# Exp one group at a time, first loads of two stages issued a stage earlier, Silu after the gate matmuls

### Which function is being tuned?

```python
x = x + _layernorm(_L0_attn_ref(_layernorm(x), Wq, bq, Wk, bk, Wv, bv))
x = x + _layernorm(_L0_ffn_ref(_layernorm(x), w_gate, w_up, w_down))
# inside attention, for each query block and its key blocks:
#   softmax(q @ k.T / sqrt(64)) @ v
# inside the FFN (weights int / 127):
gate = jnp.einsum('bsd,hd->bsh', x, wg)
up = jnp.einsum('bsd,hd->bsh', x, wu)
return jnp.einsum('bsh,dh->bsd', jax.nn.silu(gate) * up, wd)
```

### What does the change do?

(1) The fused Exp is gone: every group has its own, and TensorE waits for the Exp of two groups before; the half of psS goes by the running number of the group. (2) qt_buf and kt_buf live from the projection stage on, and the loads of the first two head pairs are issued in that stage. (3) The first eight ctx transposes are issued in the attention stage, each pair of chunks once the spills that it reads have landed. (4) The gate matmuls signal by themselves, Silu waits for that signal, and the product waits for the up matmuls as well. (5) The buffers of q, k and ctx move in SBUF to live long enough. (6) VectorE's clearing waits for each group's Exp.

```diff
@@ _p1b, sync @@
+                if "qt_buf" in hold:
+                    for u in (0, 1):
+                        cnt = len([g for g in range(64)
+                                   if g % 2 == u % 2 and g <= 56 + u])
+                        sy.wait_ge((sm.s_qsp0, sm.s_qsp1)[u % 2], 16 * cnt)
+                        sy.wait_ge((sm.s_ksp0, sm.s_ksp1)[u % 2], 16 * cnt)
+                        sy.dma_start(hold["qt_buf"][:, (u % 2) * S:(u % 2 + 1) * S],
+                                     qkt_d[0, u, :, :]).then_inc(
+                            (sm.s_ql0, sm.s_ql1)[u % 2], 16)
...
@@ _p2, sync @@
-                for u in range(8):
-                    if u >= 2:
-                        sy.wait_ge(sm.s_spe, SGROUPS * (u - 1))
+                for u in range(2, 8):
...
+                    sy.wait_ge(sm.s_spe, SGROUPS * (u - 1))
...
+                for t in range(8):
+                    Ct = t // 4
+                    for h01, sems in ((0, (sm.s_cs00, sm.s_cs01)),
+                                      (1, (sm.s_cs10, sm.s_cs11))):
+                        for par in (0, 1):
+                            ncnt = (Ct - par) // 2 + 1 if Ct >= par else 0
+                            if 28 + ncnt > 0:
+                                sy.wait_ge(sems[par], 16 * (28 + ncnt))
+                    sy.dma_start_transpose(
+                        ctxb[:, (t % 8) * 1040:(t % 8 + 1) * 1040],
+                        ctxT_d[:, t * 128:(t + 1) * 128]).then_inc(s_ct[t % 8], 16)
@@ _p2, tensor @@
-                            if gi >= 2:
-                                te.wait_ge(sm.s_exp, u * SGROUPS + EXP_REACH[gi - 1])
...
-                        par = gi % 2
+                            te.wait_ge(sm.s_exp, gg - 1)
+                        par = gg % 2
@@ _p2, scalar @@
-                        if fuse:
-                            s.wait_ge(sm.s_spe, gg + 2)
-                            src_ap = psS[:].rearrange(
-                                "p (g b c) -> p b g c", g=2, b=2)[:, :, :, 0:w]
...
-                            s.activation(dst_ap, src_ap, AF.Exp).then_inc(sm.s_exp, 2)
-                            gi += 2
...
+                    for gi in range(SGROUPS):
...
+                        s.wait_ge(sm.s_spe, gg + 1)
+                        src_ap = psS[:, par * 1024:(par + 1) * 1024].rearrange(
+                            "p (b c) -> p b c", b=2)[:, :, 0:w]
+                        dst_ap = arenaB[:].rearrange("p (b c) -> p b c", b=2)[
+                            :, :, acol:acol + w]
+                        s.activation(dst_ap, src_ap, AF.Exp).then_inc(sm.s_exp, 1)
@@ _p2, vector @@
-                        v.wait_ge(sm.s_exp, u * SGROUPS + EXP_REACH[gi + 1])
+                        v.wait_ge(sm.s_exp, gg + 1)
@@ _p3a, sync: for t in range(NT) @@
                     if t >= 8:
                         sy.wait_ge(sm.s_v3a, t // 2 - 3)
                         sy.wait_ge(sm.s_v4a, t // 2 - 3)
-                    sy.dma_start_transpose(
-                        ctxb[:, (t % 8) * 1040:(t % 8 + 1) * 1040],
-                        ctxT_d[:, t * 128:(t + 1) * 128]).then_inc(s_ct[t % 8], 16)
+                        sy.dma_start_transpose(
+                            ctxb[:, (t % 8) * 1040:(t % 8 + 1) * 1040],
+                            ctxT_d[:, t * 128:(t + 1) * 128]).then_inc(s_ct[t % 8], 16)
@@ _p4, tensor, after the eight gate matmuls @@
+                        mm.then_inc(sm.s_sp30, 1)
@@ _p4, scalar @@
-                        s.wait_ge(sm.s_gu, ghc + 1)
+                        s.wait_ge(sm.s_sp30, ghc + 1)
@@ _p4, vector @@
                         v.wait_ge(sm.s_sg, ghc + 1)
+                        v.wait_ge(sm.s_gu, ghc + 1)
```

More of the change, by code:

```diff
@@ L98 @@
 MS_INC_PER_U = sum(1 for t in range(1, NP_) if MEMSETS[t])
[L100 to L115, removed]
-        if fuse:
-            fused_at.add(gi)
-            acc += 2
-            gi += 2
[L120 to L130, removed]
 def _v_plan():
@@ L337, in _p1b @@
         v_sb = hold["v_sb"]
+        qstage = hold.get("qstage")
+        kstage = hold.get("kstage")
+        if qstage is None:
+            qstage = es_v.enter_context(
+                nc.sbuf_tensor("qstage", [128, 2 * 512], BF16, side="right"))
+            kstage = es_v.enter_context(
+                nc.sbuf_tensor("kstage", [128, 2 * 512], BF16, side="right"))
         with (
             nc.sbuf_tensor("xn1T", [128, 2 * 8 * 512], BF16) as xn1T,
-            nc.sbuf_tensor("qstage", [128, 2 * 512], BF16) as qstage,
-            nc.sbuf_tensor("kstage", [128, 2 * 512], BF16) as kstage,
             nc.psum_tensor("qp", [128, 2 * 512], F32) as qp,
@@ L391, in _ @@
                         ).then_inc((sm.s_trl0, sm.s_trl1)[c % 2], 16)
+                if "qt_buf" in hold:
[7 more added lines that the diff above has]
+                            (sm.s_ql0, sm.s_ql1)[u % 2], 16)
+                        sy.dma_start(hold["kt_buf"][:, (u % 2) * S:(u % 2 + 1) * S],
+                                     qkt_d[1, u, :, :]).then_inc(
+                            (sm.s_ql0, sm.s_ql1)[u % 2], 16)
             @blk.tensor
@@ L461, in _p2 @@
         A = ARENA_COLS
+        ctxb = hold["ctxb"]
+        qt_buf, kt_buf = hold["qt_buf"], hold["kt_buf"]
+        s_ct = (sm.s_ctl0, sm.s_ctl1, sm.s_ctl2, sm.s_ctl3,
+                sm.s_ctl4, sm.s_ctl5, sm.s_ctl6, sm.s_ctl7)
         with (
-            nc.sbuf_tensor("qt_buf", [128, 2 * S], BF16) as qt_buf,
-            nc.sbuf_tensor("kt_buf", [128, 2 * S], BF16) as kt_buf,
             nc.sbuf_tensor("arenaB", [128, 2 * A], BF16) as arenaB,
@@ L479, in _ @@
             def _(sy):
[L480 to L483, removed]
-                for u in range(8):
-                    if u >= 2:
-                        sy.wait_ge(sm.s_spe, SGROUPS * (u - 1))
+                for u in range(2, 8):
+                    sy.wait_ge(sm.s_qsp0, 16 * 4 * NCH)
+                    sy.wait_ge(sm.s_qsp1, 16 * 4 * NCH)
+                    sy.wait_ge(sm.s_ksp0, 16 * 4 * NCH)
+                    sy.wait_ge(sm.s_ksp1, 16 * 4 * NCH)
+                    sy.wait_ge(sm.s_spe, SGROUPS * (u - 1))
                     sy.dma_start(qt_buf[:, (u % 2) * S:(u % 2 + 1) * S],
@@ L501, in _ @@
                         if gg >= 2:
-                            if gi >= 2:
-                                te.wait_ge(sm.s_exp, u * SGROUPS + EXP_REACH[gi - 1])
-                            else:
-                                te.wait_ge(sm.s_exp, gg - 1 if u == 0 else
-                                           (u - 1) * SGROUPS + EXP_REACH[SGROUPS])
-                        par = gi % 2
+                            te.wait_ge(sm.s_exp, gg - 1)
+                        par = gg % 2
                         t = 0 if gi < 8 else gi - 7
@@ L550, in _ @@
             def _(s):
[L551 to L554, removed]
                 for u in range(8):
-                    gi = 0
-                    while gi < SGROUPS:
+                    for gi in range(SGROUPS):
                         gg = u * SGROUPS + gi
[L560 to L563, removed]
-                            s.wait_ge(sm.s_spe, gg + 2)
-                            src_ap = psS[:].rearrange(
-                                "p (g b c) -> p b g c", g=2, b=2)[:, :, :, 0:w]
-                            dst_ap = arenaB[:].rearrange(
-                                "p (b c) -> p b c", b=2)[:, :, acol:acol + 2 * w]
-                            dst_ap = dst_ap.rearrange("p b (g c) -> p b g c", g=2)
-                            s.activation(dst_ap, src_ap, AF.Exp).then_inc(sm.s_exp, 2)
[L571 to L579, removed]
+                        par = gg % 2
+                        t = 0 if gi < 8 else gi - 7
+                        acol, w = s_cols(t, gi)
+                        s.wait_ge(sm.s_spe, gg + 1)
[4 more added lines that the diff above has]
+                        s.activation(dst_ap, src_ap, AF.Exp).then_inc(sm.s_exp, 1)
             @blk.vector
@@ L627, in _p3a @@
         NI = NT // 2
+        ctxb = hold["ctxb"]
         with (
-            nc.sbuf_tensor("p3_ctx", [128, 8 * 1040], BF16) as ctxb,
             nc.sbuf_tensor("p3_x", [128, 8 * DM], F32) as xb3,
@@ L936, in _ @@
                         for dc in range(8):
[L937 to L940, removed]
+                            mm = te.matmul(gsl,
+                                           wg_sb[:, dc * FF + hc * 128:dc * FF + (hc + 1) * 128],
+                                           x2T[:, par * 8 * 512 + dc * 512:par * 8 * 512 + (dc + 1) * 512],
+                                           start=(dc == 0), stop=(dc == 7))
+                        mm.then_inc(sm.s_sp30, 1)
                         for dc in range(8):
@@ L1067, in build_nc @@
             nc.sbuf_tensor("v_sb", [128, 32 * 1040], BF16, side="right"))
+        if phases >= 3:
+            hold["qt_buf"] = es_v.enter_context(
+                nc.sbuf_tensor("qt_buf", [128, 2 * S], BF16, side="right"))
```

(8 more changed lines are left out.)

### Where does the old version spend its time?

How to read it: one execution, slowest core, us unless ns; L and a number is a source line. 1 busy time by engine, 2 the same in 40 slices (tenths; PEclk the granted TensorE clock), 3 DMA queues, 4 the chain that set the end, 5 groups by cost and what they waited for, 6 DMA issues and landing times.

```text
span 2604.9 us, 31227 instructions; the slowest of 8 cores (2591.5 to 2604.9 us)
## 1 busy us (share of the span) xinstructions
PE 1630.7 (63%) x11234; PEld 804.2 (31%) x11234; DVE 874.2 (34%) x2724; ACT 594.3 (23%) x650; POOL 339.1 (13%) x510
## 2 busy tenths in 40 slices
PE   0089999644444445200000089999999999999995
PEld 0034444233333333200000034444444444444442
DVE  3423434233322233137777511231313122222223
ACT  2411111244444444002222210121212121212111
POOL 1012121011100111200000011111121111111110
PEclk9999999866566666655555589999999999999997
DMA  9833232211111010496666394557576757575853
GB/s 227 253 76 86 67 83 58 89 50 50 46 43 45 29 38 18 86 187 157 146 148 154 113 114 45 49 95 79 88 87 77 97 73 102 68 108 68 109 56 111
DMA packets 359495, 239.32 MB, mean 92 GB/s; under 512 B 313008, under 2 KB 314672, under 8 KB 357296
## 3 DMA queue, kind: packets, MB, share of 16 engines
q0 software_dynamic: 225456, 111.33, 30.5%
q1 hardware_dynamic: 120064, 92.43, 14.5%
q10 hardware_dynamic: 13824, 33.56, 4.0%
HBM read 205.53 MB, written 75.63 MB: 108 GB/s over the span
## 4 chain that ended last, share of the span: by engine, by line
PE 39%; DVE 6%; DMA 6%; SPq 3%; ACT 2%; issue 1%; ACTq 1%; DVEq 0%; POOL 0%; POOLq 0%
PE gp L937 13%; PE upp L942 13%; PE yp L954 6%; DMA xn_d<-p_xn 5%; PE upp L954 3%; PE gp L954 3%; SPq L676 3%; DVE p_x L752 1%; ACT p_xn L822 1%; DVE y_sb L1015 1%; DMA p_ctx<-ctxT_d 1%; DVE bst3b L758 1%; DVE p_attn L709 1%; DVE bst3b L760 1%; SPq L912 0%
## 5 line engine op out<-in xcount | busy, mean ns | idle before, releaser
L937 PE MATMUL gp<-x2T,wg_sb 128*128 128x512 bf16 x1536 | 375.8, 389 | 479.7 <-DMA x2T<-xn_d 443.7
L942 PE MATMUL upp<-x2T,wu_sl 128*128 128x512 bf16 x1536 | 365.2, 381 | 0.0
L937 PEld LDWEIGHTS gp<-x2T,wg_sb 128*128 128x128 bf16 x1536 | 152.1, 99 | 670.2 <-issue 497.5
L1003 DVE TENSOR_TENSOR hswb<-upp,sgbuf 128x512 bf16<-128x512 f32 x192 | 132.8, 691 | 590.3 <-ACT sgbuf L981 590.3
L519 PE MATMUL psS<-qt_buf,kt_buf 64*64 64x64 bf16 (+2 forms) x3232 | 137.0, 318 | 280.1 <-ACT arenaB L570 260.3
L883 POOL DMA_DIRECT2D wu_sl<-wuT x192 | 168.2, 879 | 1033.7 <-PE upp L942 605.0
L570 ACT ACTIVATE arenaB<-psS 128x1536 bf16<-128x1536 f32 (+1 forms) x144 | 222.6, 1546 | 289.3 <-PE psS L519 289.3
L981 ACT ACTIVATE sgbuf<-gp 128x512 bf16<-128x512 f32 x192 | 114.7, 597 | 570.6 <-PE upp L942 570.5
L942 PEld LDWEIGHTS upp<-x2T,wu_sl 128*128 128x128 bf16 x1536 | 151.3, 99 | 185.3 <-issue 7.4
L954 PE MATMUL yp<-wd_sb,hswb 128*128 128x512 bf16 x768 | 197.1, 379 | 14.0 <-DVE hswb L1003 14.0
L408 PE MATMUL qp<-xn1T,wq_sb 128*128 128x512 bf16 x512 | 122.6, 383 | 123.6 <-DMA xn1T<-xn_d 123.6
(11 more groups left out here) (84 smaller groups left out, 1254.2 us busy)
## 6 DMA issues: line engine op xcount, KB each, us to landing
wu_sl<-wuT POOLq DMA_DIRECT2D x192, 256.0 KB, 4.7
xbuf<-x_in SPq DMA_DIRECT2D x32, 512.0 KB, 11.2
p_x<-x_in SPq DMA_DIRECT2D x32, 512.0 KB, 9.6
x_d<-p_x ACTq DMA_DIRECT2D x32, 512.0 KB, 6.8
x1f<-x_d SPq DMA_DIRECT2D x32, 512.0 KB, 4.7
out<-obuf POOLq DMA_DIRECT2D x32, 512.0 KB, 5.7
ctxT_d<-cstage POOLq DMA_DIRECT2D x128, 65.0 KB, 2.0
xn_d<-xn1buf ACTq DMA_DIRECT2D x32, 256.0 KB, 8.2
```

The costliest lines, as they stand in the source:

```text
L937: te.matmul(gsl, wg_sb[:, dc * FF + hc * 128:dc * FF + (hc + 1) * 128], x2T[:, par * 8 * 512 + dc * 512:par * 8 * 512 + (dc + 1) * 512], s ...
L942: mm = te.matmul(usl, wu_sl[:, (hc % 4) * 1024 + dc * 128: (hc % 4) * 1024 + (dc + 1) * 128], x2T[:, par * 8 * 512 + dc * 512:par * 8 * 51 ...
L1003: v.tensor_tensor(hswb[:, hc * 512:(hc + 1) * 512], upp[:, (ghc % 2) * 512:(ghc % 2 + 1) * 512], sgbuf[:, (ghc % 2) * 512:(ghc % 2 + 1) * ...
```

### How fast was the old version?

| what | value |
|---|---|
| time, median of 3 runs | 2606.07 us |
| profiled execution, its own time | 2606.46 us |
| span of its slowest core | 2604.9 us |
| projection stage ends, first score matmul | about 491 us, 504.13 us |
| last spill of attention, first ctx transpose issued | 1068.15 us, 1079.64 us |
| first FFN matmul | 1510.42 us |
| busy in 520 to 1180 us: TensorE, ScalarE, VectorE | 262.98, 234.98, 203.58 us |
| busy in 1560 to 2604 us (1044 us): TensorE | 962.84 us |
| TensorE idle before L954, ended by VectorE's hswb | 14.0 us in 8 chunks |
| issue to landing, median: wg, wd, ctx transposes | 36.3, 72.4, 9.2 us |
| granted TensorE clock, attention and layernorm stages | 0.61, 0.50 to 0.56 |

### What was expected?

In the attention stage, ScalarE was to become the limit once matmuls run under the Exps. Terms 143 + 10 + 48 + 6 = 207 us off 2606 give 2399 us, put at 2395 us for clock, range 2360 to 2435 us.

### Faster or slower?

Faster: a run takes 7.4% less time than it did.

The kernel after takes 2412.29 us (median of 9 runs) against 2606.42 us (median of 10 runs of before beside them): the ratio is 0.9258 with a 95% interval of 0.9248 to 0.9269. Forecast were 2395 us, between 2360 and 2435 us. Some executions of every kernel here run with one die at a lower granted clock and take up to 12% longer; what follows is read from the others.

What follows compares the result with a forecast made beforehand.

Steps and rivals of the forecast that it cites:

- The Exp term: Attention stage: with one Exp per group, matmuls run under Exps and ScalarE becomes the limit; 143 us saved over eight head pairs.
- The load of q and k: Before the first score matmul: the first q/k load moves under the previous stage, saving some 10 of 13.39 us.
- The layernorm stage: VectorE's waits for ctx transposes, 43.95 and 29.05 us: the first eight land earlier, saving 48 of these 73 us.
- The price of the weights: Layernorm stage: x loads, later transposes and stores still meet the weight loads, so only 48 of 73 us count.
- The Silu term: FFN: Silu moves under the up matmuls; only chunk ends gain, about 0.7 of 1.75 us each, 6 us in all.
- a better granted clock: Whole kernel: denser work may be granted a little more clock, taking the forecast from 2399 to 2395 us.
- The rival: Attention stage: split Exps do not overlap matmuls, adding 69 us; kernel near 2675 us; chance 0.02 of over 2% slower.

### Why was the prediction right, and where its terms were off?

**The main cause.** The attention stage was bound by taking turns: TensorE filled both halves of the score tile, then one fused Exp read both while TensorE waited. With one Exp per half the matmuls hide under the Exp of the other half. This is shown from both sides. With the split Exps alone in the kernel before, it took 2459 us, which is 147 us of the 194 us between 2606.42 and 2412.29 us; the eight score phases fell from 415.7 us to 269.2 us. With the split Exps kept but TensorE made to wait for the Exp just before, it took 2666.76 us (one execution), slower than the 2606 us of the fused kernel, with 1.60 us per middle group instead of 0.80 us. The number of Exps rose from 168 to 312 and ScalarE's busy time in the stage only from 240.7 to 247.5 us.

**The Exp term, right.** The forecast took 804 ns for an Exp of 768 elements from a row and put 1.02 us for 1024 elements by the slope to 1.45 us for 1536; measured were 808 and 1032 ns. It gave 17.9 us per head pair and 143 us in all; the score phases gave 18.3 us each, 146.5 us. The row of the fused Exps of 1536 elements in the attention stage of before:

```profile
L570 ACT ACTIVATE arenaB<-psS 128x1536 bf16<-128x1536 f32 x112 | 162.5, 1451 | 121.9 <-PE psS L519 121.9
```

The slope between the rows is (1451 - 808) / 768 = 0.837 ns per element; the two forms of the kernel after alone, 768 and 1024 elements, give 0.875 ns. The Trainium skill, "ScalarE: Activation LUTs" (Step-by-step), says that the engine puts through an element per cycle and lane whatever the function, measured as 0.833 ns an element; the slope of 0.837 ns agrees. The 808 and 1451 ns together leave about 0.17 us of fixed cost, and it is small beside the wait that a fused Exp imposes.

**Not in the sum: the context phases.** The forecast gave the early transposes of ctx no price where they now run. The context phases, in which TensorE multiplies with v and the results are spilled, grew by 9.2 us on the slowest core, 7.1 us of it in the last head pair, where the early transposes run; as means of the eight cores by 6.9 us and 5.1 us. There the spills of ctx landed in 4.6 us (median) instead of 1.9 us, and since two staging tiles per head are all there is, VectorE waited 9.7 us for spills and TensorE 6.6 us for VectorE's copies, where with the transposes moved back it was 3.3 and 2.7 us. With them moved back, that phase took 22.9 us instead of 27.2 us (20.8 instead of 25.5 us as means of the eight cores). The Trainium skill, "DMA: Bandwidth & Descriptors" (Queues, rings and completion order), says that each DMA engine takes its queues in turn, a packet at a time; that agrees with spills on one queue slowed by transposes on another, though no run here separates it from other ways of sharing.

**The load of q and k, right.** The forecast let the first load run under the stage before. TensorE's wait before the first score matmul fell from 13.39 to 3.06 us, 10.3 us where 10 were forecast (9.0 us as a mean of the eight cores). The kernel with the early load and the new Silu order, but without the early transposes, took 2450.47 us (median) against 2459 us with the split Exps alone, 9 us less.

**The layernorm stage, right in its mechanism, too large in its size.** The forecast took both waits of VectorE for a transpose, 43.95 and 29.05 us, as time that the early transposes remove, and let the transfers that still meet the weights take back 25 of these 73 us; it gave no working for the 25. Measured, the first sum of x came 61 us earlier and not 73 us. Of the first wait 12 us could not go: the attention block ends with a DRAIN of 11.06 us on GpSimd, in both kernels and on every core, and the first tile is taken up 11.47 us after the last spill although its transposes had landed 22 us before. That is the step that the term had wrong. The price of the weights was near: the lead fell from 61 us to 39 us by the fifth iteration on the slowest core, and from 60 to 43 us as a mean of the eight cores, so 17 to 22 us went where 25 were counted. With the weights held back the fifth sum came 23 us earlier (mean of the eight cores), so the contention is real. It shows as issues of late transposes that stood 21 to 23 us each and as a store that held VectorE for 10.2 us. The stage as a whole shortened by 36.8 us on the slowest core, by 36.8 to 55.2 us over the eight cores, and by 42.8 us on their average, 11 or 5 us less than the forecast 48. The weights pay too: their wd part landed in 90.6 us instead of 72.4 us (medians). With the weights held back and loaded behind the iterations it was 74.2 us. Most likely the x loads and stores of the early iterations, which now fall into the same stretch, cost the difference; no run varied them alone.

**The Silu term, wrong: 6 us forecast, 0.9 us measured (mean of the eight cores).** The step that failed is that a shorter wait at the chunk end is a shorter chunk. TensorE's wait for the last product, in sum over the eight chunks, fell from 14.0 to 8.0 us as forecast. Yet a late chunk takes 133.14 us before and 133.12 us after (2178.62 to 2311.76 us and 1994.58 to 2127.70 us). Before each next chunk TensorE pauses 5.15 us in both kernels. It leaves that pause at a lower granted clock (0.50 in after is 1.2 GHz), and in after it stays there longer. Windows around this pause, before and then after (length, busy us of the five engines, granted clock, DMA share, GB/s):

```profile
2312.00:2316.00 4.00, 4.00 (x13) 1.50 (x12) 0.00 (x0) 0.00 (x0) 0.00 (x0) 0.63 0.00 0
2316.00:2320.00 4.00, 4.00 (x20) 1.78 (x19) 0.69 (x1) 1.88 (x2) 0.88 (x1) 1.00 0.20 17
```

```profile
2128.00:2132.00 4.00, 4.00 (x11) 1.44 (x10) 0.00 (x0) 0.59 (x1) 0.00 (x0) 0.50 0.00 0
2132.00:2136.00 4.00, 4.00 (x19) 1.78 (x18) 0.69 (x1) 1.78 (x3) 0.88 (x1) 0.95 0.04 3
```

The first eight up matmuls behind the pause show it, timeline of before, then of after:

```profile
2315.06 1.89 PE L942 MATMUL upp<-x2T,wu_sl 128*128 128x512 bf16 x8
2316.79 1.46 PE L937 MATMUL gp<-x2T,wg_sb 128*128 128x512 bf16 x6
```

```profile
2131.07 2.57 PE L918 MATMUL upp<-x2T,wu_sl 128*128 128x512 bf16 x8
2133.47 1.89 PE L912 MATMUL gp<-x2T,wg_sb 128*128 128x512 bf16 x8
```

From the first gate matmul behind the pause (2311.76 and 2127.70 us) to the first of the next step it took 5.03 us before and 5.77 us after, 0.74 us of the 0.75 us that were won at the chunk's end. It is so in every kernel measured: the first four steps (of eight gate and eight up matmuls each) of a late chunk take 15.4 us in the two kernels with the old order (before, and the split Exps alone) and 16.2 us in the four with the new one, as means of the eight cores, and the chunk takes 133.1 us in all six. From the first FFN matmul to the end the slowest core saved 2.8 us, but the average of the eight cores only 0.9 us (1092.8 to 1092.0 us), while the cores of one kernel differ by up to 3 us. The split Exps alone, with the old order, stand at 1092.7 us, the other three kernels with the new one at 1090.5 to 1091.6 us. So the new order may be worth 1 to 2 us; they lie in the first four chunks, and why these differ stays open. That the kept pause and the later rise of the clock belong together is read from these rows; no run varied the pause by itself.

**The sum.** 146.5 - 9.2 + 10.3 + 36.8 + 2.8 - 3.1 = 184.1 us in the profiled execution, which lies 10 us above the median of its kernel, against 207 us from the terms; by the medians it is 194 us. As means of the eight cores the stretches save 146.1 - 6.9 + 9.0 + 42.8 + 0.9 - 3.1 = 188.8 us, 18 us less than 207: the context phases 7 us, the layernorm stage 5 us, the Silu 5 us, the stretch up to the last projection matmul 3 us, which the forecast did not count and whose cause stays open, and the load of q and k 1 us, less 3 us that the Exps brought more. The forecast came close because its Exp term, over two thirds of the sum, was right; all the others were too high or missing. It took off 4 us more for a better granted clock. The clock granted in the attention stage did rise, from 0.63 to 0.68, but TensorE hides under ScalarE in the score phases, and no run shows that it brought time.

**The rival.** The forecast's strongest way to the other side was that split Exps do not overlap the matmuls and add 69 us. That did not come true. When the overlap was taken away, though, the score phases took 517.1 us against 415.7 us fused: 101 us, more than the 69 us that the forecast gave that way, and the kernel came out 60 us slower than before with the early loads still helping it.

### What carries over to other kernels?

A double buffer that is read by one instruction over both halves is a single buffer. Before fusing two instructions to save their fixed cost, compare that cost (here 0.17 us) with the time of the engine that must then wait (here 0.86 us of matmuls and 0.25 us of hand-overs per pair). A transfer issued a stage earlier should be priced twice: where it now runs, and where the next ones of its kind, which could not be moved, still stand behind the same bulk load. And of a wait at the start of a block only the part goes that lies behind the end of the block before, here 11.47 us after the last spill.

### What did the runs show of the hardware that was not expected?

- An engine's queue can stand on a transpose: while the weights loaded (12 MB as they land in SBUF, 2 x 3072 KB and 4 x 1536 KB), a single issue of a ctx transpose occupied SyncE's queue for 21 to 23 us (16 to 25 us in before); with the weights held back the same issue took 1.2 to 2.5 us. Loads of x behind it in program order waited as well.
- The attention block ends with a DRAIN of GpSimd of 11.06 us behind its last spill, on all eight cores of before and after; the other engines' DRAINs there take 0.24 to 1.29 us (core 7 of after), and all of them wait for the longest.
- Time saved just before a pause of TensorE can be given back just after it: 0.75 us less waiting at each chunk's end, 0.74 us more behind the pause, chunk period 133.14 and 133.12 us.
- 2.1 MB of transposes, issued within 15 us, went with a landing time of the 65 KB spills of 4.6 us (median) instead of 1.9 us; over the eight cores it is 3.7 to 4.6 us with them and 1.9 to 2.0 us without.
